# The gate projected in the first stage, statistics by halves, and the first head's mask made between the evacuations of G

**Trace summary.** One profiled execution on the slowest core, in us unless ns is written; L12 is line 12 of the kernel. 1 busy time (PEld: TensorE's weight loads), 2 busy tenths in 40 slices (PEclk: granted clock), 3 DMA queues, 4 the chain that ended last, 5 costly groups with the idle time before them and its releaser, 6 DMA issues.

```text
span 4463.9 us, 30335 instructions
## 1 busy us (share of the span) xinstructions
PE 3680.6 (82%) x8480; PEld 1534.5 (34%) x8480; DVE 3404.2 (76%) x2200; ACT 2903.9 (65%) x2043; POOL 2721.8 (61%) x1329
## 2 busy tenths in 40 slices
PE   4888888889488888888948888888894888888888
PEld 1333333344133333334413333333441333333344
DVE  6999986176699998617669999862766999976276
ACT  6999963053699996305369999630536999953053
POOL 5999974120499997412059999741205999974120
PEclk7999998899699999889969999988996999999899
DMA  1222220000122222000012222200001222220000
GB/s 51 90 94 94 95 87 0 0 0 1 50 90 94 95 94 87 0 0 0 1 50 90 94 94 94 87 0 0 0 3 47 94 92 97 95 82 0 0 0 8
DMA packets 63262, 229.17 MB, mean 51 GB/s; under 512 B 8660, under 2 KB 9480, under 8 KB 61544
## 3 DMA queue, kind: packets, MB, share of 16 engines
q1 hardware_dynamic: 63080, 227.04, 15.3%
HBM read 223.34 MB, written 3.67 MB: 51 GB/s over the span
## 4 chain that ended last, share of the span: by engine, by line
PE 43%; DVE 25%; issue 17%; POOL 8%; ACT 5%; DMA 1%; DVEq 1%; SPq 0%; POOLq 0%; ACTq 0%
PE PS L997 42%; DVE ARENA L801 13%; POOL ARENA L431 7%; DVE ARENA L779 2%; DVE ARENA L771 2%; DVE PS L725 2%; ACT ARENA L587 1%; POOL ARENA L414 1%; DMA STREAM<-in_x 1%; PE PS L1215 1%; DVE ST L696 1%; DVE ARENA L968 1%; ACT ARENA L576 0%; ACT L587 0%; DVE ARENA L925 0%
## 5 line engine op out<-in xcount | busy, mean ns | idle before, releaser
L997 PE MATMUL PS<-ARENA,IDENT 128*128 128x512 f32 x3872 | 1874.1, 626 | 421.9 <-DVE ARENA L801 262.5
L431 POOL TENSOR_TENSOR ARENA<-ARENA 128x1024 f32<-128x1024 f32 x768 | 1859.2, 2455 | 62.6 <-ACT ARENA L576 56.7
L801 DVE TENSOR_TENSOR_SCAN ARENA<-PS,ARENA 128x1024 f32<-128x1024 f32 x768 | 1701.3, 2267 | 29.0 <-POOL ARENA L431 24.2
L997 PE MATMUL PS<-ARENA 128*128 128x512 f32 (+6 forms) x3312 | 1368.5, 574 | 109.3 <-DVE ARENA L968 27.8
L997 PEld LDWEIGHTS PS<-ARENA,IDENT 128*128 128x128 f32 x3872 | 710.9, 195 | 1585.6 <-DVE ARENA L801 683.2
L997 PEld LDWEIGHTS PS<-ARENA 128*128 128x128 f32 (+4 forms) x3312 | 598.5, 186 | 866.6 <-issue 740.6
L587 ACT ACTIVATE ARENA<-ARENA,GCOL,A 128x2048 f32<-128x2048 f32 x384 | 783.8, 2087 | 8.4 <-DVE ARENA L771 6.0
L393 POOL TENSOR_TENSOR ARENA<-ARENA 96x1024 f32<-96x1024 f32 (+1 forms) x136 | 324.5, 2386 | 444.3 <-ACT ARENA L516 433.7
L576 ACT ACTIVATE ARENA<-ARENA 128x1024 f32<-128x1024 f32 x192 | 384.4, 2002 | 0.0
L665 ACT ACTIVATE ARENA<-ARENA,A 128x4608 f32<-128x4608 f32 x48 | 197.7, 4135 | 174.4 <-PE PS L997 174.0
L454 POOL COPY ARENA<-ARENA 128x1024 f32<-128x1024 f32 x36 | 59.9, 1676 | 333.1 <-PE PS L1215 274.9
(11 more groups left out here) (136 smaller groups left out, 2660.0 us busy)
## 6 DMA issues: line engine op xcount, KB each, us to landing
ARENA<-bc_rows SPq DMA_DIRECT2D x288, 512.0 KB, 4.1
STREAM<-bc_rows SPq DMA_DIRECT2D x96, 512.0 KB, 3.6
STREAM<-in_x SPq DMA_DIRECT2D x8, 768.0 KB, 5.6
ARENA<-in_w SPq DMA_DIRECT2D x8, 576.0 KB, 8.5
ARENA<-in_ke SPq DMA_DIRECT2D x4, 1008.0 KB, 12.7
out_x<-STREAM SPq DMA_DIRECT2D x4, 768.0 KB, 4.3
ARENA<-in_wout SPq DMA_DIRECT2D x8, 288.0 KB, 10.1
ARENA<-in_win SPq DMA_DIRECT2D x4, 480.0 KB, 14.0
```

Of the source, the lines that this page charges most:

```text
L431: nc.gpsimd.tensor_tensor(slot, slot, by, ALU.mult).then_inc(drive_ready, 1)
L801: v.tensor_tensor_scan(w, a, w, 0.0, ALU.mult, ALU.add).then_inc(h_ready, 1)
L997: return nc.tensor.matmul(to, w, x, start=start, stop=stop)
```

**Starting point.**

| what | value |
|---|---|
| time, median of 3 | 4471.56 us |
| the profiled execution, its own time | 4465.71 us |
| span of its profile | 4463.9 us |
| PE busy | 3680.6 us (82%) |
| DVE busy | 3404.2 us (76%) |
| ACT busy | 2903.9 us (65%) |
| POOL busy | 2721.8 us (61%) |
| chain that ended last | PE 43%, DVE 25%, issue 17%, POOL 8%, ACT 5% |
| scans L801, 768 of them | 1701.3 us, 2267 ns each |
| ring inputs on POOL L431, 768 of them | 1859.2 us, 2455 ns each |
| table loads of ACT at L568 and L587 | 188 and 188, 1283 ns each |

**Computes.**

```python
x = x + L0(_gn(x))      # gate of layer 0: y = LN(y1+y2+y3+y4) * gamma + beta
                        #                  y = y * silu(z); out = y @ W_out, z from x @ W_in
x = x + L1(_gn(x))
x = x + L2(_gn(x))
x = x + L3(_gn(x))      # per head: Y = (G * L) (X * dt), G = C B^T, L = exp of differences, causal
# _gn: groups of 6 channels, mean and variance over all pixels, eps 1e-5
```

**Change tried.** The gate z is projected and put through Silu in the first stage, between softplus and the first scans, stored to a buffer in HBM (`z_rows`), and fetched back at unit 36 of the loop together with the output weight and x. The second stage loses the projection and the second normalization of x; its layer norm and output go by halves of the pixels, and the sums of two of the three channel blocks are made ahead of the barrier. The group statistics of layers 1 to 3 are taken at the end of the stage before, as each half of x is finished. The padded buffers of layers 1 and 2 lie elsewhere or are cleared one stage earlier, and VectorE waits for that only ahead of the padded write. In the sixth stage the first head's inputs are turned ahead of G, G goes through three pairs of banks where it had four, and the first head's masked matrix is made strip by strip between the evacuations.

```diff
+                    if u == 1:
+                        for i in range(DB):
+                            sp.wait_ge(z_act[0], b * DB + (i + 1))
+                            settle(sp)
+                            sp.dma_start(z_rows[i], ZS[i]).then_inc(z_stored, 16)
                     sp.dma_start(BS[u], bc_rows[u:u + 1, :].to_broadcast([128, T])).then_inc(b_row[u], 16)
...
+                    if u == 2 * NS + 4:
+                        sp.wait_ge(z_stored, b * (16 * DB) + 16 * DB)
+                        sp.wait_ge(weight_ready, b * (UNITS * 2) + 4 * NS)
+                        sp.wait_ge(decay_ready, b * (UNITS * 2) + 4 * NS)
+                        settle(sp)
+                        for i in range(DB):
+                            sp.dma_start(Z0[:, i, :], z_rows[i]).then_inc(z_in, 16)
+                        sp.dma_start(WOUT, whole(wout)).then_inc(wout_in, 16)
+                        sp.dma_start(X[:, :, :], x[bass.ds(b, 1)].rearrange("o p c t -> (o p) c t")).then_inc(x_in, 16)
...
-                sp.dma_start(X[:, :, :], x[bass.ds(b, 1)].rearrange("o p c t -> (o p) c t")).then_inc(x_in, 16)
-                sp.dma_start(WOUT, whole(wout)).then_inc(wout_in, 16)
...
                 stage_end(pool, b, 1)
+                nc.gpsimd.memset(PAD1[:, :, :, :], 0.0).then_inc(pads_clear, 1)
                 diagonals(DIAG1, lambda d, t: DW1[:, d, t:t + 1], CB, TAPS_PE, CP).then_inc(diags_ready[1], 1)
                 stage_end(pool, b, 2)
 
-                nc.gpsimd.memset(PAD1[:, :, :, :], 0.0).then_inc(pads_clear, 1)
+                nc.gpsimd.memset(PAD2[:, :, :, :], 0.0).then_inc(pads_clear, 1)
                 for c in range(CB):
                     m = len(TAPS_POOL) - 1
                     add_products(YP1[:, c, :], PROD1, 2 + c, FIRST + m * c, m, pool_conv_done[1])
                 stage_end(pool, b, 3)
-                nc.gpsimd.memset(PAD2[:, :, :, :], 0.0).then_inc(pads_clear, 1)
...
+                def gate(d):
+
+                    act.wait_ge(z_ready[0], b * DB + (d + 1))
+                    nc.scalar.activation(ZS[d], banks(2 * d), ACT.Silu).then_inc(z_act[0], 1)
+
+                def place_row(d):
+
                     act.wait_ge(dt_ready, b * DB + (d + 1))
+                    act.wait_ge(z_act[0], b * DB + (1, DB, DB)[d])
                     if d == 2:
                         act.wait_ge(s_ready, b * (4 * DB) + 2)
-                    nc.scalar.activation(row, DT[:, d, :], ACT.Copy).then_inc(dt_placed, 1)
+                    nc.scalar.activation(banks(PLACES[d][0]), DT[:, d, :], ACT.Copy).then_inc(dt_placed, 1)
                     nc.scalar.activation(grid(DTT[:, d, :]), turned(DT[:, d, :]), ACT.Copy).then_inc(dt_placed, 1)
+
+                def place_col(d):
...
+                gate(0)
+                place_row(0)
+                gate(1)
+                place_col(0)
+                gate(2)
+                place_row(1)
+                place_col(1)
                 weights(0)
                 turn(0)
-                place(2)
+                place_row(2)
+                place_col(2)
...
-                square(0, SQ0, Y0)
-                layer_std(0, R0, 2, DI, EPS5[:, 0:1])
-                for i in range(DB):
-                    act.wait_ge(z_ready[0], b * DB + (i + 1))
-                    nc.scalar.activation(Z0[:, i, :], banks((4, 6, 0)[i]), ACT.Silu).then_inc(z_act[0], 1)
+                nc.scalar.preload_act_table_set("natural_log")
+                for h in range(2):
+                    for i in range(DB):
+                        cols = slice(h * HALF, (h + 1) * HALF)
+                        act.wait_ge(centered[0], b * (2 * DB) + (DB * h + i + 1))
+                        nc.scalar.activation(SQ0[:, i, cols], Y0[:, i, cols], ACT.Square).then_inc(squares[0], 1)
+                for h in range(2):
+                    r = R0[:, h * HALF:(h + 1) * HALF]
+                    act.wait_ge(square_sum[0], b * 2 + (h + 1))
+                    st.done(nc.scalar.activation(r, PS[:, 2 + h, :], ACT.Ln, bias=EPS5[:, 0:1], scale=1.0 / DI))
+                    nc.scalar.activation(r, r, ACT.Exp, scale=-0.5).then_inc(std_ready[0], 1)
                 stage_end(act, b, 2)
...
+                def statistics(c, h):
+
+                    return v.bn_stats(ST[:, c, h, :], X[:, c, h * HALF:(h + 1) * HALF])
+
                 def group_norm(layer, to):
 
-                    for c in range(CB):
-                        for h in range(2):
-                            ins = v.bn_stats(ST[:, c, h, :], X[:, c, h * HALF:(h + 1) * HALF])
-                    st.done(ins)
-                    settle(dve)
...
-                center(0, Y0, 0, DI, 0)
+                for h in range(2):
+                    dve.wait_ge(mean_sum[0], b * 2 + (h + 1))
+                    for i in range(DB):
+                        yi = Y0[:, i, h * HALF:(h + 1) * HALF]
+                        v.scalar_tensor_tensor(yi, PS[:, h, :], -1.0 / DI, yi, ALU.mult, ALU.add).then_inc(centered[0], 1)
+                dve.wait_ge(z_in, b * (16 * DB) + 16 * DB)
+                for h in range(2):
+                    half_cols = slice(h * HALF, (h + 1) * HALF)
+                    dve.wait_ge(centered[0], b * (2 * DB) + DB * (h + 1))
+                    dve.wait_ge(std_ready[0], b * 2 + (h + 1))
+                    for i in range(DB):
+                        yi = Y0[:, i, half_cols]
+                        ins = v.scalar_tensor_tensor(yi, yi, SMALL0[:, 3, i:i + 1], R0[:, half_cols], ALU.mult, ALU.mult)
+                    st.done(ins)
+                    for i in range(DB):
+                        yi = Y0[:, i, half_cols]
+                        ins = v.scalar_tensor_tensor(yi, yi, SMALL0[:, 4, i:i + 1], Z0[:, i, half_cols], ALU.add, ALU.mult)
+                    ins.then_inc(gated[0], 1)
+
                 dve.wait_ge(x_in, b * 32 + 32)
-                for c in range(CB):
-                    ins = v.tensor_scalar(XN[:, c, :], X[:, c, :], GM[:, c, 0:1], GV[:, c, 0:1], ALU.subtract, ALU.mult)
-                ins.then_inc(xn_again, 1)
-                center(0, Y0, 0, DI, 1)
                 for h in range(2):
-                    normalize(0, Y0, SMALL0[:, 3, :], R0, h)
-                for h in range(2):
-                    for i in range(DB):
-                        dve.wait_ge(z_act[0], b * DB + (i + 1))
-                        yi, zi = Y0[:, i, h * HALF:(h + 1) * HALF], Z0[:, i, h * HALF:(h + 1) * HALF]
-                        ins = v.scalar_tensor_tensor(yi, yi, SMALL0[:, 4, i:i + 1], zi, ALU.add, ALU.mult)
-                    ins.then_inc(gated[0], 1)
-
-                def residual(layer, first=2):
-
+                    half_cols = slice(h * HALF, (h + 1) * HALF)
                     for c in range(CB):
-                        dve.wait_ge(layer_out[layer], b + 1 if layer == 0 else b * CB + (c + 1))
-                        ins = v.tensor_tensor(X[:, c, :], X[:, c, :], banks(first + 2 * c, 2, CP), ALU.add)
-                        if c == CB - 1 and layer < 3:
-                            st.done(ins)
-                    return ins
-
-                residual(0)
+                        dve.wait_ge(layer_out[0], b * (2 * CB) + (CB * h + c + 1))
+                        ins = v.tensor_tensor(X[:, c, half_cols], X[:, c, half_cols], PS[0:CP, 4 + 2 * c + h, :], ALU.add)
+                    st.done(ins)
+                    for c in range(CB):
+                        ins = statistics(c, h)
+                st.done(ins)
+                settle(dve)
                 stage_end(dve, b, 2)
 
-                dve.wait_ge(pads_clear, b * 4 + 2)
                 group_norm(1, [inner(PAD1[:, c], K1) for c in range(CB)])
...
+                    for h in range(2):
+                        xc, oc = half(X, h)[:, c, :], half(O1, h)[:, c, :]
+                        dve.wait_ge(layer_out[1], b * (2 * CB) + (2 * c + h + 1))
+                        st.done(v.tensor_scalar(oc, PS[0:CP, 2 * c + h, :], SMALL1[:, 3, c:c + 1], SMALL1[:, 4, c:c + 1],
+                                                ALU.add, ALU.mult))
+                        st.done(v.tensor_tensor(xc, xc, oc, ALU.add))
+                        ins = statistics(c, h)
+                st.done(ins)
+                settle(dve)
                 stage_end(dve, b, 3)
...
+                def mask(first, last):
+
+                    at = slice(TRI[first], TRI[last + 1])
+                    dve.wait_ge(g_kept, b * SB + (last + 1))
+                    ins = v.tensor_tensor(EE[0][:, at], EE[0][:, at], GT[:, at], ALU.mult)
+                    ins.then_inc(m_parts, 1)
+
+                scale_inputs(0)
                 for s in range(SB):
                     dve.wait_ge(g_ready, b * SB + (s + 1))
-                    g, at = banks(2 * (s % 4)), TRI[s]
+                    g, at = banks(2 * (s % 3)), TRI[s]
                     ins = v.tensor_tensor(GT[:, at:at + 128], g[:, 128 * s:128 * s + 128], TRIM[:, :], ALU.mult)
                     if s < SB - 1:
```

(181 more changed lines are left out.)

2 lines of the change are left out of this document (removed).

**Predicted.** GpSimd and VectorE in the scan loop set the long first stage, left nearly alone. Gains at the joints less costs, 12 + 5 + 5 + 2.5 + 7 - 3.5 = 28 us per image, gave 4357 us, range 4320 to 4395.

**Outcome.** Faster: a run takes 2.6% less time than it did.

The changed kernel took 4354.94 us (median; 4354.15 to 4357.62), the kernel before in the same job 4470.31 us (4460.09 to 4478.37). The ratio is 0.9744, with a 95% interval from 0.9726 to 0.9761: 115 us less, faster. The profiled execution took 4354.15 us, its span is 4352.2 us against 4463.9 before.

A forecast was written before the change was run, and what follows sets the result against it.

The forecast's parts named there:

- The second stage at 27 us: Second stage, 41.9 us before, was expected at about 27; block sums delaying the barrier by 2.5 left 12 us gained.
- the joint behind it: Joint ahead of the third stage, 9.9 us before: earlier cleared pads and statistics by halves should take 5 us off.
- Going by halves: Second stage: working by halves was counted within its fall to about 27 us, with no size of its own.
- The joints ahead of layers 2 and 3: Joints ahead of the fourth and fifth stages, 12.8 and 8.3 us before: 5 and 2.5 us should come off.
- The first head's mask: Sixth stage: the 6.60 us mask spread between G's evacuations, with first transposes ahead of G, should gain 7 us.
- The cost in the first stage: Ahead of and in the scan loop: 3 us lost to Silus and table load, 0 to 1 for moving z.
- the feared delay: Scan loop: fetching z, x and output weight holds back B and C rows, early Silus delay GpSimd; over 30 us per image.
- the 4500 us: Whole kernel: about 4500 us, the strongest way to end slower, from over 30 us per image; chance of slower 0.02.

**Why the prediction was right, and which of its terms were off.**

The forecast was 4357 us, range 4320 to 4395, from a gain of 28 us per image; measured were 4354.94 us and, in the traces, 27.8 us per image.

- **The main cause** is that the chain between the scans and layer 1, where the engines wait for one another, lost its longest piece: the gate's projection and Silu, the second normalization of x and the wait for x. From the last scan to the first output product an image took 32.56 us before and 22.05 after (mean of four): 10.5 us per image, 42 of the 115 us. With the gate's projection put back there, and everything else of the change kept, the kernel took 4404.05 us, 49 more; with x and the output weight fetched late as well it took 4417.67, another 14. The gate cost so much because the sums of squares waited 7 us longer for it and its three Silus came last on ScalarE, so that the output matmuls started 25.5 us into the stage and not 12.8. The 63 us of both are more than the 42, as they were put back into a new order: the stretch then took 38.09 us, 5.5 more than in the kernel before. In the traces 2.5 of these lie ahead of the gate's first product, as the barrier ahead of the fetch of x now waits for two block sums; 1.8 in the first products, at a lower granted clock; and 1.2 behind the first logarithm, where two more table loads stand ahead of the Silus. None of the three was tried alone.
- **The second stage at 27 us** was forecast, from 41.9: the trace shows 27.36 in the first image. The net gain up to layer 1, 12 us for the stage and 5 for the joint behind it, was set too high: 14.2 per image on average. It is 16.6 in the first image, whose row was used, but 14.4, 13.2 and 12.7 in the others. There that stretch took less time before: in the first image the first 20 products behind the second normalization took 10.56 us at a granted clock of 0.84, in the second 8.87 at 1.00. And in the last image it took 1.7 us more after.
- **Going by halves** was counted among that stage's gains, and its size was not measured: no run tried it alone. The kernel before already gated and projected by halves. Logarithm and exponential by halves took two more table loads of 1.28 us with the gate put back behind them. Adding to x by halves helped: from the last output product to the normalized image of layer 1 the kernel before took 12.3 us, and with statistics and clearing put back behind the barriers, but the addition by halves kept, 10.7.
- **The joints ahead of layers 2 and 3** were forecast at 5 and 2.5 us; 5.7 and 2.4 were measured. With statistics and clearing put back behind the barriers the kernel took 4387.92 us, 33 more, so the work did not return as a wait ahead of the barrier: earlier halves of x were being measured while TensorE made the later ones.
- **The first head's mask** was forecast at 7 us together with the early turning; 7.35 were measured up to the first output. With the mask in one piece the kernel took 4376.63 us, 21.7 more. The mechanism has a second part that the forecast did not name: the first product took 7.99 us right behind the strips, at a granted clock of 1.00, and 10.29 at 0.77 behind a mask of 4.97 us, in which TensorE stood nearly idle.
- **The cost in the first stage** was set at 3 us for the Silus and up to 1 for the transfers. Measured were 0.5 from the first statistics to the last scan: the first scan of the loop started 2.1 us later behind the last scan of time steps, but those had begun 1.0 earlier, and the loop itself lasted 533.15 where it had lasted 533.87. Nothing of the feared delay from z, x and the weight fetched in the loop is seen; for the 4500 us named with it, that delay would have had to be 36 us per image by the forecast's own sum, and not just over 30. With the gate put back the loop lasted 535.5, with or without transfers of x inside it; why it is shorter behind a later start was not followed up.
- **A term that was missing** is 1.6 us per image in the fifth stage, which the change does not edit. It is a loss: 28 of its matmul records took 14.0 us at a granted clock of 0.88 where they took 12.3 at 1.00. So the sum is closer than its terms, and that is luck: 2.8 us of gain too much up to layer 1 and these 1.6 stood against 3.0 us of cost too much in the first stage, and smaller misses.

**What to carry to other kernels.**

Look for gains at the joints between stages, where each engine waits for another, and price a piece there by what stands behind it in the chain, not by its own busy time: the gate's projection and three Silus, about 12 us of TensorE and 3 of ScalarE, cost 12 us of every image when put back into the second stage and half a microsecond ahead of the scan loop. Work that needs only a finished part (statistics of a half, a strip of a mask, a buffer's zeros) goes ahead of the barrier or between the evacuations. Before summing, read the stretch in all turns of the loop, as the first turn here promised 2.4 us more than the mean. And do not take parts put back one by one for a full account because their sum fits: compare the stretches in the traces as well.

**What the runs showed of the hardware beyond that.**

TensorE's granted clock took back part of what the joints gained. In the fifth stage the same 28 matmul records took 12.3 us before and 14.0 after, in each of the four images. That stretch of image 1 in the kernel before (span, busy time of PE, PEld, DVE, ACT and POOL, granted clock, DMA share, GB/s):

```profile
928.68:940.98 12.30, 12.26 (x28) 5.19 (x28) 8.40 (x7) 8.25 (x9) 3.36 (x2) 1.00 0.01 1
```

And in the changed kernel:

```profile
903.78:917.77 13.99, 13.95 (x28) 5.78 (x28) 9.52 (x7) 9.32 (x10) 4.47 (x2) 0.88 0.00 0
```

The granted clock stands behind POOL: 1.00 is 2.4 GHz throughout, 0.88 a stretch partly at 1.2. The engine's own idle time right ahead of the records was shorter, not longer (2.03 us against 3.18). With statistics and clearing put back behind the barriers the records took 12.3 us again in three images, but 13.7 in the fourth. So the loss goes with the shorter joints in most images; by what path was not settled.

ScalarE reloads its tables in the middle of a layer norm by halves. ScalarE of the changed kernel, second stage of image 1:

```profile
648.36 0.69 ACT L651 ACTIVATE ARENA<-PS,EPS 128x512 f32<-128x512 f32 x1
649.06 1.28 ACT L652 ACT_TABLE_LOAD   x1
650.36 0.63 ACT L652 ACTIVATE ARENA<-ARENA 128x512 f32<-128x512 f32 x1
651.00 1.28 ACT L651 ACT_TABLE_LOAD   x1
652.30 0.69 ACT L651 ACTIVATE ARENA<-PS,EPS 128x512 f32<-128x512 f32 x1
```

L651 is the logarithm and L652 the exponential. With the table set "natural_log" loaded ahead, each change between them costs ScalarE 1.28 us. The Trainium skill, "ScalarE: Activation LUTs", section "Table sets: the hidden batching unit", says that the set natural_log_exp_and_others holds both functions; in the softplus of this kernel, behind a load of that set at 1136.54, the trace of the changed kernel has exponential and logarithm in turn with no load up to 1156.37. A second stage with that set was not tried.
